# Perceiver block: attention scores from packed key planes, or from four heads in four row groups

## What was changed

The scores of a quarter come from the keys as they are projected, `kT_hi` and `kT_lo`, and from `q_hi` and `q_lo`. Each head has its own 32 rows of the array and its own PSUM bank; a head and a tile of keys take three matmuls of 32 rows by 128 columns, and the four heads are issued in turn. The key planes, the query planes, their zeroing and all copies of keys and queries are gone. A slot is now a head (all four key tiles), so all scores of a quarter are issued at once, after the exponentials of the quarter before (in the last three quarters two heads at a time). Every quarter has the same order: scores, V, mix of the quarter before, T, K. Weights of the later layers have places of their own, are loaded once during the body, and serve both batches; only the cross output weight is loaded again over the freed `wkv` for batch 1. Slots of the later layers and of the weight quantisation are numbered anew.

```diff
-PLANES = 3
-K_COPIES_FIRST, K_COPIES = 6, 8
-Q_COPIES_FIRST, Q_COPIES = 4, 12
...
 def plan_pieces():
-    plan = {}
...
+    plan = []
+    for q in range(QUARTERS):
+        u, m = divmod(q, C)
+        if m == 0:
+            first, t, next_t = u, C - 1, u + 1
         else:
-            t = int(u == UNITS - 1)
...
+            first, t, next_t = u + 1, m - 1, u + 2
+        pieces = []
+        if q == 0:
+            pieces += [("V", n, 0) for n in range(1, C - 1)]
+        if first < UNITS:
+            pieces.append(("V", t, first))
+        if q in W_AT:
+            pieces.append(("W", W_AT.index(q), None))
+        if next_t < UNITS:
+            pieces.append(("T", t, next_t))
+        if first < UNITS:
+            pieces.append(("K", t, first))
+        plan.append(pieces)
+    return plan
+
+
+W_AT = (5, 9, 13, 17)
 PLAN = plan_pieces()
-PROLOGUE = ([("T", c, 0) for c in range(C)] + [("K", m, 0) for m in range(C)] + [("T", c, 1) for c in range(C)]
-            + [("V", t, 0) for t in range(2)])
-ORDER = PROLOGUE + [p for g in sorted(PLAN) for p in PLAN[g]]
+PROLOGUE = ([("T", c, 0) for c in range(C)] + [("K", m, 0) for m in range(C - 1)] + [("T", c, 1) for c in range(C - 1)]
+            + [("V", 0, 0)])
...
+PAIRED = QUARTERS - C + 1
...
-        kS = sb("kS", [P, C, PLANES, UK], F32R)
-        k_hi = sb("k_hi", [P, 2, UK], F32R)
-        k_lo = sb("k_lo", [P, UK], F32R)
+        kT_hi = sb("kT_hi", [P, C, UK], F32R)
+        kT_lo = sb("kT_lo", [P, C, UK], F32R)
+        q_hi = sb("q_hi", [P, B, C, TQ], F32R)
+        q_lo = sb("q_lo", [P, B, C, TQ], F32R)
...
-        q1S = sb("q1S", [P, C, PLANES, 2 * TQ], F32R)
-        with ExitStack() as first_batch:
-            q0S = first_batch.enter_context(nc.sbuf_tensor("q0S", [P, C, PLANES, 2 * TQ], F32R))
-        over_planes = sb("over_planes", [P, C, E])
+        w_out = sb("w_out", [P, C, E])
+        aWq_sb = sb("aWq_sb", [P, C, E])
+        aWk_sb = sb("aWk_sb", [P, C, E])
+        aWv_sb = sb("aWv_sb", [P, C, E])
         lk_blocks = sb("lk_blocks", [P, LH, TQ])
-        spare = sb("spare", [P, E])
-        qS = (q0S, q1S)
-        with ExitStack() as until_copied:
-            q_hi = until_copied.enter_context(nc.sbuf_tensor("q_hi", [P, B, C, TQ], F32R))
-            q1_lo = until_copied.enter_context(nc.sbuf_tensor("q1_lo", [P, C, TQ], F32R))
-        over_q = sb("over_q", [P, C, E])
         with ExitStack() as until_projected:
             wkv_hi, wkv_lo = (
                 until_projected.enter_context(nc.sbuf_tensor(name, [P, C, 2 * E], F32R))
                 for name in ("wkv_hi", "wkv_lo"))
-        over_wkv = sb("over_wkv", [P, 4, C, E])
+        over_wkv = sb("over_wkv", [P, C, E])
...
+        wo_sb = (w_out, over_wkv)
...
-            def move_keys(m, u):
-
-                if u:
-                    sp.wait_ge(scored, slot_of(u - 1, m, UT - 1) + 1)
-                sp.wait_ge(hi, HI["K", m, u] + 1)
-                n = K_NUM["K", m, u] % 2
...
-            def move_queries(b, places, src):
-                for plane, quadrant, head in places:
-                    sp.dma_start(q_place(b, plane, quadrant, head).bitcast(F32), src[head_rows(head)].bitcast(F32)
-                                 ).then_inc(q_moved[b], 16)
...
-            for g in range(ALL_SLOTS):
-                for kind, index, u in PLAN.get(g, ()):
-                    if kind == "K":
-                        move_keys(index, u)
+            later_loads = ((w_out, xWo, wo_loaded[0]), (aWq_sb, aWq, w_loaded["q"]), (aWk_sb, aWk, w_loaded["k"]),
+                           (aWv_sb, aWv, w_loaded["v"]))
+            for q in range(QUARTERS):
+                for kind, index, u in PLAN[q]:
                     if kind == "T" and index == C - 1 and u + 1 < UNITS:
                         reload_raw(u + 1)
...
+                if q == 0:
+                    sp.wait_ge(done["bias_added"], B)
+                    sp.dma_start(bias_rows[:, 1], abo.partition_broadcast(P)).then_inc(abo_loaded, 16)
+                if q in LATER_LOADS:
+                    place, w, loaded = later_loads[LATER_LOADS.index(q)]
+                    sp.wait_ge(exped, UT * q)
+                    sp.dma_start(place[:], weight(w)).then_inc(loaded, 16)
+                if q == CROSS[-1] // UT + 1:
                     sp.wait_ge(done["cross_proj"], 1)
-                    sp.dma_start(aWk_sb[0], weight(aWk)).then_inc(w_loaded["k", 0], 16)
-                if g == GQK[-1] + 1:
-                    sp.wait_ge(done["gqk_done"], 1)
-                    sp.dma_start(aWv_sb[0], weight(aWv)).then_inc(w_loaded["v", 0], 16)
-                    sp.dma_start(aWo_sb, weight(aWo)).then_inc(awo_loaded, 16)
+                    sp.dma_start(w_out[:], weight(aWo)).then_inc(awo_loaded, 16)
             sp.wait_ge(piece, LAST_OF_WKV)
-            for n, w, place in zip("oqkv", (xWo, aWq, aWk, aWv), (wo_sb, aWq_sb, aWk_sb, aWv_sb)):
-                sp.dma_start(place[1], weight(w)).then_inc(w_loaded[n, 1], 16)
+            sp.dma_start(over_wkv[:], weight(xWo)).then_inc(wo_loaded[1], 16)
...
             def split_K(m, u):
-                n = K_NUM["K", m, u]
-                if n >= 2:
-                    _, m2, u2 = K_ORDER[n - 2]
-                    act.wait_ge(k_moved[m2], k_moved_at(u2))
                 act.wait_ge(piece, NUM["K", m, u] + 1)
-                nc.scalar.activation(k_hi[:, n % 2], bank_of["K", m, u][:], ACT.Identity, bias=bk_col[:, m:m + 1]
+                nc.scalar.activation(kT_hi[:, m], bank_of["K", m, u][:], ACT.Identity, bias=bk_col[:, m:m + 1]
                                      ).then_inc(hi, 1)
...
             def exps(g):
-                q, t = divmod(g, UT)
+                q, j = divmod(g, HG)
                 act.wait_ge(maxed, g + 1)
-                if t == 0 and q >= 2:
+                if j == 0 and q >= 2:
                     act.wait_ge(mixed, B + q - 1)
-                for j in range(HG):
-                    ins = nc.scalar.activation(ex[:, q % 2, t, j], score[t][:, j * TQ:(j + 1) * TQ], ACT.Exp,
+                for t in range(UT):
+                    ins = nc.scalar.activation(ex[:, q % 2, t, j], score[j][:, t * TQ:(t + 1) * TQ], ACT.Exp,
                                                bias=negmax[:, t, j:j + 1], accum_out=sums[:, q % 2, t, j:j + 1])
                 ins.then_inc(exped, 1)
...
-            def scores(g):
-                u, (m, t) = g // SLOTS, divmod(g % SLOTS, UT)
+            pe.wait_ge(drained, free_at["V", 0, 0])
+            values(0, 0)
+
+            def scores(q, heads):
+
+                u, m = divmod(q, C)
                 b = u // UNITS_PER_B
-                if g >= UT:
-                    pe.wait_ge(exped, g - UT + 1)
-                else:
-                    pe.wait_ge(drained, NUM["T", C - 1, 1] + 1)
-                if t == 0:
-                    pe.wait_ge(k_moved[m], k_moved_at(u))
-                    if g == 0:
-                        pe.wait_ge(q_moved[0], 16 * Q_COPIES_FIRST)
-                        pe.wait_ge(q_placed, HG)
-                        pe.wait_ge(q_low_placed, HG)
-                    if g == SLOTS * UNITS_PER_B:
-                        pe.wait_ge(q_moved[1], 16 * Q_COPIES)
-                k = slice(t * P, (t + 1) * P)
-                for plane in range(PLANES):
-                    ins = nc.tensor.matmul(score[t][:, plane * TQ:(plane + 2) * TQ], kS[:, m, plane, k], qS[b][:, m, plane],
-                                           start=plane == 0, stop=True, skip_group_check=True)
-                ins.then_inc(scored, 1)
-
-            def mix_tile(q, t):
+                pe.wait_ge(drained, NUM["K", m, u] + 1)
+                if q:
+                    pe.wait_ge(exped, HG * (q - 1) + heads.stop)
+                if q < C:
+                    pe.wait_ge(q_lo_out, m + 1)
+                if q == 0:
+                    pe.wait_ge(q_out, C)
+                    pe.wait_ge(drained, NUM["T", C - 2, 1] + 1)
+                for t in range(UT):
+                    for kT, qT, first in ((kT_hi, q_hi, True), (kT_hi, q_lo, False), (kT_lo, q_hi, False)):
+                        for j in heads:
+                            ins = nc.tensor.matmul(score[j][:, t * P:(t + 1) * P],
+                                                   kT[head_rows(j), m, t * P:(t + 1) * P], qT[head_rows(j), b, m],
+                                                   start=first, stop=kT is kT_lo)
+                            if t == UT - 1 and kT is kT_lo:
+                                ins.then_inc(scored, 1)
+
+            def mix_one(q, t, j):
                 b, m = q // (C * UNITS_PER_B), q % C
-                for j in range(HG):
-                    ins = nc.tensor.matmul(att[b][D * j:D * j + D, m * TQ:(m + 1) * TQ],
-                                           vn[:, q % 2, t, j * D:(j + 1) * D], ex[:, q % 2, t, j],
-                                           start=False, stop=True, skip_group_check=True)
-                return ins
```

(223 more changed lines are left out.)

140 lines of the change are left out of this document (37 added, 103 removed).

## What the kernel has to compute

```python
# x: (2, 128, 512)   ctx_1024: (2, 2048, 512)   16 heads, D = 32
q = (input @ Wq + bq).reshape(b, tq, H, D).transpose(0, 2, 1, 3)
kv = (encoded_features @ Wkv + bkv).reshape(b, tk, 2, H, D).transpose(2, 0, 3, 1, 4)
k, v = (kv[0], kv[1])
scores = jnp.einsum('bhqd,bhkd->bhqk', q, k) / math.sqrt(D)
attn = jax.nn.softmax(scores, axis=2)          # over the queries
out = jnp.einsum('bhqk,bhkd->bhqd', attn, v)
out = out.transpose(0, 2, 1, 3).reshape(b, tq, H * D)
return out @ Wo + bo
...
x = x + _L0_xattn_ref(_layernorm(x, axis=-1), ctx_1024, ...)
x = x + _L0_attn_ref(_layernorm(x, axis=-1), ...)   # 4 local heads, 12 causal linear heads
x = x + _L0_ffn_ref(_layernorm(x, axis=-1), ...)    # FP6 grid, blocks of 32
```

## Where the time went without the edit

| | before |
|---|---|
| time, median of 3 runs | 392.37 us (390.87 to 394.54) |
| profiled execution | 393.26 us, span 391.4 us |
| PE busy | 360.9 us (92%) |
| ACT busy | 253.2 us (65%) |
| DVE busy | 236.7 us (60%) |
| POOL busy | 56.8 us (15%) |
| chain that ended last | PE 79%, DVE 7%, SP queue 4%, ACT 3%, DMA 3% |
| mean granted PE clock | 0.956 of full |
| PE busy, slice by slice (tenths, 40 slices) | 8968999999999999999999999999999945687994 |
| granted PE clock, same slices | 9998999999999999999999999999999975898599 |

### One profiled run, no edit

How to read it: one execution, slowest core, us unless ns; L and a number is a source line. 1 busy time by engine, 2 the same in 40 slices (tenths; PEclk the granted TensorE clock), 3 DMA queues, 4 the chain that set the end, 5 groups by cost and what they waited for, 6 DMA issues and landing times.

```text
span 391.4 us, 7606 instructions
## 1 busy us (share of the span) xinstructions
PE 360.9 (92%) x2693; PEld 287.7 (74%) x2693; DVE 236.7 (60%) x435; ACT 253.2 (65%) x1160; POOL 56.8 (15%) x61
## 2 busy tenths in 40 slices
PE   8968999999999999999999999999999945687994
PEld 8847788888888888888868868888777833445473
DVE  2646566877777787787556446566535773536092
ACT  3424678887877788788758867798666983615000
POOL 7030011111121111111202111111111131110020
PEclk9998999999999999999999999999999975898599
DMA  7965341474436446734556367233333259200000
GB/s 249 371 160 161 76 141 29 104 213 101 116 96 190 107 101 204 204 97 108 174 172 206 83 194 265 53 90 90 87 88 81 57 136 343 87 28 0 2 0 27
DMA packets 28838, 49.79 MB, mean 127 GB/s; under 512 B 4728, under 2 KB 9088, under 8 KB 27904
## 3 DMA queue, kind: packets, MB, share of 16 engines
q1 hardware_dynamic: 28784, 49.30, 43.9%
q10 hardware_dynamic: 16, 0.00, 0.0%
HBM read 23.60 MB, written 0.52 MB: 62 GB/s over the span
## 4 chain that ended last, share of the span: by engine, by line
PE 79%; DVE 7%; SPq 4%; ACT 3%; DMA 3%; issue 3%; POOL 0%; POOLq 0%; DVEq 0%; ACTq 0%
PE score L777 11%; PE att L784 7%; PE proj L704 7%; PE proj L705 7%; PE proj L703 7%; PE proj L694 6%; PE proj L696 6%; PE proj L695 6%; PE proj L685 4%; SPq L338 3%; PE score L751 2%; PE score L718 2%; PE proj L908 2%; DMA over_wkv<-in_L_xattn_Wo 1%; ACT ex L626 1%
## 5 line engine op out<-in xcount | busy, mean ns | idle before, releaser
L626 ACT ACTIVATE ex<-score,negmax 128x128 f32<-128x128 f32 x512 | 180.7, 372 | 53.8 <-DVE negmax L1258 52.6
L1258 DVE TENSOR_REDUCE negmax<-score 128x4 f32<-128x512 f32 x128 | 87.5, 685 | 69.7 <-PE score L777 69.2
L626 ACT ACTIVATION_READ_ACCUMULATOR ex<-score,negmax 128x1 f32 x512 | 107.8, 211 | 0.0
L437 POOL TENSOR_TENSOR vn<-v,rsums 128x512 f32<-128x512 f32 x31 | 37.0, 1192 | 246.0 <-DVE rsums L1269 246.0
L694 PE MATMUL proj<-ctxT_hi,wkv_hi 128*128 128x512 f32 x128 | 50.8, 397 | 0.0
L696 PE MATMUL proj<-ctxT_hi,wkv_lo 128*128 128x512 f32 x128 | 50.6, 395 | 0.0
L695 PE MATMUL proj<-ctxT_lo,wkv_hi 128*128 128x512 f32 x128 | 50.5, 395 | 0.0
L703 PE MATMUL proj<-wkv_hi,ctxT_hi 128*128 128x512 f32 x128 | 50.3, 393 | 0.0
L705 PE MATMUL proj<-wkv_hi,ctxT_lo 128*128 128x512 f32 x128 | 50.3, 393 | 0.0
L704 PE MATMUL proj<-wkv_lo,ctxT_hi 128*128 128x512 f32 x128 | 50.3, 393 | 0.0
L777 PE MATMUL score<-q1S,kS 128*128 128x256 f32 x192 | 37.6, 318 | 1.7 <-DMA kS<-k_lo 1.7
(11 more groups left out here) (235 smaller groups left out, 449.1 us busy)
## 6 DMA issues: line engine op xcount, KB each, us to landing
kS<-k_hi SPq DMA_DIRECT2D x128, 64.0 KB, 2.0
kS<-k_hi SPq DMA_DIRECT2D x64, 128.0 KB, 2.4
raw<-in_ctx SPq DMA_DIRECT2D x7, 1024.0 KB, 5.8
kS<-k_lo SPq DMA_DIRECT2D x56, 128.0 KB, 2.3
raw<-in_ctx SPq DMA_DIRECT2D x2, 512.0 KB, 5.0
ex<-in_L_xattn_Wkv SPq DMA_DIRECT2D x2, 512.0 KB, 6.2
v<-in_L_xattn_Wq SPq DMA_DIRECT2D x1, 1024.0 KB, 9.9
ex<-in_L_xattn_Wkv SPq DMA_DIRECT2D x1, 1024.0 KB, 9.6
```

What stands on the lines that cost most here:

```text
L437: nc.gpsimd.tensor_tensor(vn[:, q % 2].rearrange("p t (j d) -> p t j d", j=HG), v[:, u % 2, :, m * P:(m + 1) * P].rearrange("p t (j d) -> ...
L626: ins = nc.scalar.activation(ex[:, q % 2, t, j], score[t][:, j * TQ:(j + 1) * TQ], ACT.Exp, bias=negmax[:, t, j:j + 1], accum_out=sums[:, ...
L1258: nc.vector.tensor_reduce(negmax[:, t], score[t][:].rearrange("p (j q) -> p j q", j=HG), AX.X, ALU.max, negate=True).then_inc(maxed, 1)
```

## On the chip

Change in run time: +1.9%.

The kernel after the change takes 398.65 us (median of 20 runs, 397.63 to 399.66) against 392.48 us in the same comparison: ratio 1.0187, 95% interval 1.0161 to 1.0213. It is 1.9% slower, where 376 us were forecast.

What follows compares the result with a forecast made beforehand. TensorE was taken to set the time through the body, by how long a quarter's score matmuls hold it. The sum was 392 - 10 (scores) - 13 (outside the body) + 7 (wait for exponentials) = 376 us, range 358 to 412.

Steps and rivals of the forecast that it cites:

- 10 less for the scores: Body: a quarter's score matmuls hold TensorE 1.1 us instead of 1.4, so 10 us less over 32 quarters.
- 7 more for a wait: Body: scores wait for all exponentials of the quarter before, a chain of nearly 8 us; 7 us allowed.
- 13 less outside it: Outside the body: key copies and the queue ahead of the last output weight go, with waits and low clock; 13 us less.
- four heads that share one stream: Scores in the body: four heads share one stream of half the old length, 0.7 us a quarter, 22 us less.
- the pace of the mix of the values: Scores in the body: 48 matmuls at the mixing's 0.032 us each take 1.5 us a quarter, 3 us more.
- The strongest way to slower: Scores: row groups' weight loads go one after another, 4.9 us a quarter, about 498 us (half cost 420); slower at all 0.30.
- 8.0 us of waiting for the output weight: Outside the body: the cross projection's 8.0 us wait for the last output weight should nearly vanish.
- 3.4 us of waiting for the key drain: Outside the body: most of the 3.4 us wait for the key drain should go.
- 3 us of low clock: Outside the body: low clock (8 tenths) after the cross projection's wait costs perhaps 3 us more, which would also go.
- The 8.3 us of the forecast: Body: TensorE's own share of a quarter, 265 us of body over 32 quarters, set beside the nearly 8 us exponential chain.

## Afterwards

### Why the prediction was wrong

Forecast were 376 us, with a range of 358 to 412 that held the measured 398.65, and a chance of 0.62 for faster; it came out 1.9% slower. Below, the body is the stretch from the first score to the last projection of keys or values, the end is the one behind it up to the normalised rows of batch 1, a quarter is 512 context rows for four heads, and a round is the four matmuls on 32 rows that make one product for four heads. Forecast were 3 us less for the body (10 less for the scores, 7 more for a wait) and 13 less outside it; measured were 9.9 more in the body and 3.6 less outside it (start 7.6 less, end 3.4 more, the rest 0.6 more), after 6.0 us of pieces that only moved from the start into the body are taken out.

**The main cause** is the row-group shape of the scores, and in the body it is the change of shape, not the time of the matmuls in it. With the scores alone put back into full-row matmuls of 256 columns, and the new order, the missing copies and the resident weights kept, the kernel takes 381.7 us instead of 398.7: the shape costs 17 us (in the profiled executions 7.2 in the body and 8.8 in the end), and all the rest of the change, measured by that kernel against the one before (393.5 us on the same chip), gives 12. The rest is no gain everywhere: with full-row scores the body is still 2.7 us longer than before, and what in the new order takes them was not separated. One 32-row matmul added ahead of each full-row block brings it back to 395.1 us: 0.44 us a block, where a round of such matmuls takes 0.11. The Trainium skill, "TensorEngine Tiling (Array Packing)", section Tiling Modes, Key Properties, says that changing the tiling mode drains TensorE; the run is in line with that, with 0.44 us for one way in and out, the small matmul included.

**The scores, forecast at 1.1 us a quarter instead of 1.4, and 10 us less in all.** This step failed. It took the middle between four heads that share one stream (0.7 us) and the pace of the mix of the values, 48 matmuls at 0.032 us each (1.5 us), and a mean of two mechanisms is no mechanism. The pace of the mix was the right one: rounds come every 0.111 us, 1.33 us a quarter, and the block of scores lasts 1.50 us from its first matmul to the next projection. With 1.5 us the term is 3 us more, not 10 less. The sum also had no term for the edges, the time lost where the shape changes: the projection ahead of the scores is followed after 0.32 us and the first one behind them after 0.34, where a projection is else followed after 0.23. The price could have been sought in the timeline before, where the mix (32 columns a head) already changes shape: the four transposes ahead of it take 0.53 us, the four behind it 0.41.

```profile
102.83 0.60 PE L685 MATMUL proj<-ident,raw 128*128 128x128 f32 x4
103.36 1.08 PE L784 MATMUL att<-ex,vn 128*32 128x128 f32 x32
104.37 0.66 PE L685 MATMUL proj<-ident,raw 128*128 128x128 f32 x4
104.78 0.60 PE L777 MATMUL score<-q0S,kS 128*128 128x256 f32 x3
```

**What sets a round.** Neither half of the queries nor two heads instead of four change its 0.11 us, so the stream of columns does not set it. A weight load of 128 columns would fit: an estimate from the recorded loads before (188 ns at 128 columns, 111 ns at 32, so 0.8 ns a column) gives 0.10 us for its columns. That it is the load and not another fixed time of a round was not tried. The Trainium skill, "TensorE: Matmul & The Clock Gate", section LDWEIGHTS, has the time of a load go with its columns and not with its rows, by its formula an estimate of 107 ns for 128 columns. The trace agrees on rows against columns: a load of 128 columns is recorded with 194 ns on 32 rows and 188 on 128; and a round of 111 ns is near the estimate.

**The strongest way to slower, loads of the four row groups one after another (498 us, or 420 at half the cost).** It did not happen: four loads pass in one round of 0.111 us, though each is recorded with 194 ns, so they overlap. The kernel did get slower, but through the edges and the end, not by this mechanism; that the direction fits is luck.

**13 us outside the body: 8.0 us of waiting for the output weight in the end, most of 3.4 us of waiting for the key drain in the start, 3 us of low clock.** The mechanism was right for the waits: both are gone, and the start gained 7.6 us. But the end got 3.4 us longer in spite of its 8.0 us, and outside the body only 3.6 us of the 13 came. The part on the low clock failed: the clock got worse. The end in windows (us; busy us of PE, PEld, DVE, ACT, POOL with counts; then the granted clock), first before, then after:

```profile
313.29:347.15 33.86, 19.65 (x177) 12.39 (x176) 19.11 (x41) 18.16 (x96) 6.88 (x7) 0.75 0.49 162
```

```profile
315.58:352.88 37.30, 31.18 (x291) 22.24 (x291) 19.17 (x41) 18.50 (x98) 5.90 (x7) 0.63 0.08 29
```

The granted clock over the stretch, 0.75 and then 0.63, is a mean of its two levels, full (2.4 GHz) and half (1.2 GHz). PE is busy 11.5 us longer, for the same mixes and for scores of 3 quarters instead of 2.5 (144 small matmuls, 30 full-row ones before). With full-row scores, and with full-row scores plus the one small matmul:

```profile
307.43:335.93 28.50, 21.64 (x183) 14.99 (x181) 19.13 (x41) 18.35 (x98) 5.89 (x7) 0.82 0.12 39
```

```profile
320.42:347.64 27.22, 21.54 (x189) 14.72 (x189) 19.14 (x41) 18.38 (x98) 5.91 (x7) 0.94 0.11 40
```

So 8.8 us of the 17 lie here. Giving the last three quarters four heads at a time left the kernel at 398.1 us, and making full-row scores ready only at the end of their block cost 0.6 us in this stretch; neither explains it. What goes with its length is the granted clock (0.63 and 37.3 us, 0.72 and 36.6 with four heads to the end, 0.82 and 28.5, 0.94 and 27.2): by an estimate from these figures 28 us of the stretch are at half clock with two heads at a time, 10 with full rows. With four heads to the end TensorE waited 5 us more for the scaled values; the windows of that run:

```profile
314.90:351.46 36.56, 24.44 (x291) 15.79 (x291) 19.02 (x41) 18.35 (x98) 5.89 (x7) 0.72 0.08 30
```

No run separated whether the row groups keep the clock low or only meet it, but the traces point to the blocks with two heads at a time. In all three kernels TensorE waits 3 to 4 us for the scaled values behind the first block of the last three quarters. Behind a two-head block it was already at half clock 0.4 us into that wait, which began at 318.09 us; behind a full-row block (wait from 309.03) it kept full clock for about 4 us from the start of the wait, and so it did behind a block with four heads in turn (from 316.47). In this order:

```profile
318.50:321.00 2.50, 0.00 (x0) 0.00 (x0) 2.50 (x7) 2.42 (x15) 1.31 (x1) 0.50 0.61 234
309.50:313.00 3.50, 1.07 (x33) 0.87 (x33) 3.50 (x8) 3.41 (x21) 1.86 (x2) 1.00 0.73 279
316.50:320.50 4.00, 0.07 (x4) 0.08 (x8) 4.00 (x8) 3.20 (x18) 1.36 (x1) 1.00 0.65 248
```

How much of the 8.8 us this explains stays open.

**7 us for scores that wait for all exponentials of the quarter before.** This step failed, on the other side: the wait is 0.8 us in the whole kernel. The chain of scores, maxima and exponentials was sized well: in the quarter whose scores start at 145.78 us the last read of a sum ends at 153.80, 8.0 us later (nearly 8 were forecast).

```profile
153.51 0.29 ACT L534 ACTIVATION_READ_ACCUMULATOR ex<-score,negmax 128x1 f32 x1
```

TensorE's own share was sized too small: the next scores come at 154.64, since a quarter of its work is 8.86 us where nothing of the later layers stands in it. The 8.3 us of the forecast divided the body by 32 quarters, but it held 29.5, which alone makes 9.1.

### What to carry to other kernels

Count changes of array shape as instructions with a price: here a lone 32-row matmul between full-row ones cost 0.44 us, as much as four full-row matmuls of 256 columns. By these figures packing small matmuls into row groups would pay when a block in that shape is long, or when it replaces more full-row matmuls than it did here (12 rounds of 0.111 us for 12 matmuls of 0.118 us); neither was run. And when a change both removes waits and reshapes matmuls, forecast and measure the two apart: here one was worth 12 us and the other cost 17.

### What the runs showed that was not expected

- A round of matmuls on 32 rows takes 0.11 us with four heads or two, 128 streamed columns or 64.
- A change of shape is paid on both sides: 0.1 us ahead of the first small matmul, and 0.1 us more on the first full one behind it, besides a longer gap between them.
- TensorE was busy without a break for 10 us and stayed at half clock (0.51). A window of the kernel after, in the quarters with two heads at a time (columns as above):

```profile
336.00:346.00 10.00, 10.00 (x71) 6.38 (x70) 4.85 (x15) 6.30 (x33) 1.35 (x3) 0.51 0.01 2
```

- A mix of 1.0 us hid the drain of a V piece; moved away from there, the kernel took 404.8 us instead of 398.7.
